# Cross attention over 32 batches: the score matmuls of a step ahead of the maxima matmuls of the next batch

## The diff under test

In the PE program, the two calls at the head of every step change places: the score matmuls of batch `n - 1` are issued first, then the maxima matmuls of batch `n`. The programs of the other engines, all waits and all buffers stay as they are.

```diff
             def slot(n, r4):
                 for s in range(PAIRS):
+                    if live(n - 1):
+                        scores(n - 1, (r4 - 1) % RING, s)
                     if live(n):
                         maxima(n, r4, s)
-                    if live(n - 1):
-                        scores(n - 1, (r4 - 1) % RING, s)
                     if s == 0:
```

## The program it belongs to

```python
Q = (x @ Wq.T + bq)      # x:   (32, 256, 256), 16 heads of 16
K = (ctx @ Wk.T + bk)    # ctx: (32, 256, 256)
V = (ctx @ Wv.T + bv)
scores = einsum('bhqd,bhkd->bhqk', Q, K) / sqrt(16)
attn = softmax(scores, axis=-1)
context = einsum('bhqk,bhkd->bhqd', attn, V)
y = context @ W_o.T + b_o + x
out = (y - mean(y)) / sqrt(var(y) + 1e-5) * gamma + beta
```

## The kernel as it stood

| | before |
|---|---|
| device time, median of 3 runs | 672.79 us (671.55 to 674.44) |
| profiled execution, its time | 670.89 us |
| profiled execution, its span | 669.1 us |
| PE busy | 592.1 us (88%) |
| PE weight loads (PEld) busy | 434.0 us (65%) |
| DVE busy | 502.7 us (75%) |
| ACT busy | 424.9 us (64%) |
| POOL busy | 348.0 us (52%) |
| chain that ended last | PE 67%, DVE 13%, issue 8%, ACT 6% |

### Its profile

How to read it: one execution, slowest core, us unless ns; L and a number is a source line. 1 busy time by engine, 2 the same in 40 slices (tenths; PEclk the granted TensorE clock), 3 DMA queues, 4 the chain that set the end, 5 groups by cost and what they waited for, 6 DMA issues and landing times.

```text
span 669.1 us, 16763 instructions
## 1 busy us (share of the span) xinstructions
PE 592.1 (88%) x6148; PEld 434.0 (65%) x6148; DVE 502.7 (75%) x779; ACT 424.9 (64%) x705; POOL 348.0 (52%) x295
## 2 busy tenths in 40 slices
PE   3258999999999998999999998999989999997772
PEld 3245677777767776777767776777767777765451
DVE  7146788888878887888878887888868888888722
ACT  1105767777666776777666766777657677776660
POOL 6222335555556666455555666455556655423347
PEclk9759999999999999999999999999989999999997
DMA  6943433344544432444444432345443333233111
GB/s 190 210 164 120 148 120 113 129 131 161 163 162 162 145 133 95 129 146 160 163 162 160 140 128 97 129 157 161 163 161 131 131 135 126 94 129 130 35 34 47
DMA packets 59798, 90.17 MB, mean 135 GB/s; under 512 B 4317, under 2 KB 38237, under 8 KB 59597
## 3 DMA queue, kind: packets, MB, share of 16 engines
q1 hardware_dynamic: 59724, 89.05, 41.1%
HBM read 26.68 MB, written 8.39 MB: 52 GB/s over the span
## 4 chain that ended last, share of the span: by engine, by line
PE 67%; DVE 13%; issue 8%; ACT 6%; SPq 2%; POOL 2%; DMA 1%; POOLq 0%; DVEq 0%; ACTq 0%
PE bank_b L242 15%; PE ctx_ps L341 14%; PE max_ps L355 13%; DVE row_max L504 8%; PE bank_a L242 7%; PE score_ps L367 7%; PE bank_b L321 3%; PE bank_a L308 3%; DVE qk_parts L516 2%; PE bank_c L308 2%; PE bank_a L291 2%; DVE qk_parts L519 2%; ACT neg_max L451 2%; ACT probs L469 2%; ACT qk_parts L444 2%
## 5 line engine op out<-in xcount | busy, mean ns | idle before, releaser
L504 DVE TENSOR_REDUCE row_max<-max_ps 128x4 f32<-128x1024 f32 x256 | 312.7, 1221 | 79.1 <-PE max_ps L355 75.6
L469 ACT ACTIVATE probs<-score_ps 128x1024 f32<-128x1024 f32 x256 | 262.1, 1024 | 120.5 <-PE score_ps L367 115.7
L355 PE MATMUL max_ps<-stack 63*128 63x256 f32 x1024 | 131.1, 335 | 45.4 <-DVE row_max L504 20.6
L625 POOL TENSOR_TENSOR xc_hi<-xc_raw,one_col 128x512 fp32r<-128x512 f32 x62 | 65.1, 1050 | 192.1 <-PE bank_c L242 134.0
L355 PEld LDWEIGHTS max_ps<-stack 63*128 63x128 f32 x1024 | 77.7, 188 | 103.9 <-DVE row_max L504 55.4
L341 PE MATMUL ctx_ps<-probs,v_ones 128*32 128x256 f32 x2048 | 137.6, 386 | 1.6 <-ACT probs L469 1.6
L631 POOL TENSOR_TENSOR xc_lo<-xc_raw,xc_hi 128x512 fp32r<-128x512 f32 x62 | 80.7, 1302 | 67.3 <-ACT rstd L464 64.4
L367 PE MATMUL score_ps<-stack 64*128 64x256 f32 x1024 | 103.6, 280 | 3.9 <-ACT probs L469 3.8
L649 POOL TENSOR_SCALAR normed<-z,mean_var,rstd 128x256 f32<-128x256 f32 x64 | 77.7, 1224 | 53.5 <-ACT rstd L464 53.1
L341 PEld LDWEIGHTS ctx_ps<-probs,v_ones 128*32 128x32 f32 x2048 | 53.5, 109 | 46.6 <-issue 14.0
L367 PEld LDWEIGHTS score_ps<-stack 64*128 64x128 f32 x1024 | 79.5, 187 | 5.8 <-issue 3.3
(11 more groups left out here) (65 smaller groups left out, 1021.3 us busy)
## 6 DMA issues: line engine op xcount, KB each, us to landing
stack<-qk_parts SPq DMA_DIRECT2D x96, 512.0 KB, 4.9
xc_raw<-in_x_t SPq DMA_DIRECT2D x32, 256.0 KB, 4.1
xc_raw<-in_c_t SPq DMA_DIRECT2D x32, 256.0 KB, 4.4
x_in<-in_x SPq DMA_DIRECT2D x32, 256.0 KB, 4.2
out<-normed SPq DMA_DIRECT2D x32, 256.0 KB, 4.3
stack<-probs SPq DMA_DIRECT2D x4, 512.0 KB, 10.0
stack<-neg_max SPq DMA_DIRECT2D x128, 8.0 KB
w_raw<-in_w SPq DMA_DIRECT2D x2, 512.0 KB, 5.5
```

The lines of the kernel that those rows point to most:

```text
L355: mm = nc.tensor.matmul(max_ps[:, side, t, :], stack[r4][rows, pl, 0, m, t * P:(t + 1) * P], stack[r4][rows, pl, 1, m, :], start=True, sto ...
L469: nc.scalar.activation(probs[:, p0:p0 + 2].rearrange("p h t s -> p (h t s)"), score_ps[:, :, :, :].rearrange("p e t s -> p (e t s)"), ACT. ...
L504: nc.vector.tensor_reduce(row_max[m][:, :, :, pl].rearrange("p t e -> p e t"), max_ps[:, :, :, :], AX.X, ALU.max).then_inc(max_done, 1)
L625: nc.gpsimd.tensor_tensor(xc_hi[bp][:, a], xc_raw[bp][:, a], one_col[:, :].unsqueeze(2).broadcast_to([P, KT, S]), ALU.mult).then_inc(xc_hi ...
```

## Forecast, written ahead of the run

It took PE to bound the kernel where the change acts. Of 0.24 us gained a batch in step 6, 0.06 is lost in step 5: 32 x 0.18 = 5.8 us off, so 667.0 us, range 661.5 to 673.5 us.

## Measured

Faster: a run takes 2.9% less time than it did.

The changed kernel takes 653.41 us (median of 6 runs, 650.08 to 655.98) against 672.51 us before (median of 6): a ratio of 0.9712, 95% interval 0.9681 to 0.9743, or 19.1 us less. The profiled execution took 653.2 us with a span of 651.4 us, 17.7 us less than the span before.

A forecast was written before the change was run, and what follows sets the result against it.

The forecast's parts named there:

- the mechanism it named: Between projection and maxima matmuls, PE waits for DVE's late release of a buffer; score matmuls moved first fill that gap.
- the most it can give is 32 x 0.24 = 7.7 us: Upper limit of the gain, from filling PE's wait on DVE in each batch: 7.7 us, or 665.1 us.
- Step 6: Maxima matmuls wait for DVE's late reduction; PE loses about 0.24 us a batch, which the 0.24 us of scores fill.
- The other seven exchanges: In the steps other than 6 the order only turns round; distance between maxima matmuls stays the same.
- Step 5: Scores come about 0.1 us late behind ACT's late exponentials; 0.06 us taken off the gain for each batch.
- The way to the other side: Scores meet ACT's late exponentials in steps 0, 1, 5, 7, PE idling 0.1 us each: 677.9 us; slower by over 0.5%: 0.12.

## Looking back

### Why the prediction was wrong

The prediction was faster, 667.0 us with a range down to 661.5; measured were 653.4. The direction and the mechanism it named were right, and explain 7 of 19 us. The main cause, 11 us, it did not see: before the change PE's code was fetched again at each of the five returns of its loop, and after it no longer.

**What was missed: the code at the returns of PE's loop.** In the kernel before, PE stood idle for 1.9 us each time its loop began anew, 9.6 us in five returns, with no wait that the profile shows, and 45 instruction packets of 16 KB, nine for each return, were fetched besides the 19 that the changed kernel needs in all. With the order left as it was and the loop moved by 164 instructions of satisfied waits, the packets and the gaps were gone and the kernel took 661.1 us, 10.9 us less. The step that failed is "the most it can give is 32 x 0.24 = 7.7 us": it took the waits on DVE in one batch for all that could change, and read one batch between two returns, where the gap does not show. It had no term for the returns, though the list of waits of the kernel before has a row for them: PE's maxima matmuls, five idle times of up to 2.1 us with no releaser.

**Why the exchange removed it: by an accident of place.** PE's program is equally long in both kernels, since the exchange only reorders its calls. With the loop of the changed order moved by 64 instructions the gaps came back, and the kernel took 683.8 us, more than before the change; moved by 16 they came back too. With the loop of the old order moved by 240 they were gone, as with 164 and 208; in blocks of 256 instructions, which no run tested by themselves, 240 on is 16 back. So it is not the new order that keeps the code: at this place the changed order lies within 16 instructions of the edge of the stretch in which code is fetched again, and the old one, counted in such blocks, within 16 on the other side; the exchange tips it. What in the exchange tips it stays open: with the scores first in step 0 alone the kernel took 674.2 us, in steps 1 to 7 alone 676.5 us, and the code was fetched again in both. That PE's program, as it reads ahead, asks for the next block before it returns, and so loses the first, fits the nine packets a return, which are more than one missing block, but was only argued.

The Trainium skill (Runtime: NRT & Kernel Launch, section Instruction fetch mechanics) says that each sequencer fetches its code over a DMA queue in 16 KiB blocks, and that a taken branch to a block outside the current window of two waits until that block is fetched. The packets' size agrees (1.05 MB / 64), and so does an idle PE at each return that fetches. The window of two does not: a loop of four batches, 4 x 384 matmuls and weight loads, is six blocks by the page's 256 instructions in one (an estimate), and in the changed kernel five returns were made without a packet, since its 19 packets are about what the program needs once (of 12296 matmuls and weight loads that ran, 5 x 1536 were repeats, and the other 4616 are 18 blocks by the same estimate). The section also gives PE 128 KiB, eight blocks, and that does hold such a loop.

**Step 6: right, and rightly sized.** Before the change, the maxima matmuls of step 6 waited for a late reduction, and the scores now fill that wait: the prediction had 0.24 us a batch, the trace shows 0.22. With the loop at a place without refetching, scores first in step 6 alone took 654.5 us, in all eight steps 654.1, in none 661.1. The other seven exchanges are worth nothing measurable, as the prediction said.

**Step 5: a loss that did not come.** The prediction took off 0.06 us a batch, because the scores of step 5 would come 0.1 us late behind ACT's exponentials. It put 0.2 us between an engine's end and PE's start, a figure that no row shows: in the wait of step 6 itself PE started 0.04 us after DVE's end (309.96 + 1.14 to 311.14), and where scores did wait for ACT, PE started 0.05 to 0.15 us after its end. The exponentials ended 0.13 us before the scores and held nothing up: the scores started when the maxima had started before, 1.31 us after the transposes ahead of them (307.31 to 308.62 before, 301.54 to 302.85 after).

**The way to the other side** was scores that meet late exponentials in four steps, at 677.9 us. It did not happen: from 100 to 560 us the list of waits after the change has no wait of the scores for ACT. The eleven that it has, 11.1 us in all against 3.8 before, lie in the first and last batches, where in turn PE's maxima waited less for DVE. A slower kernel did lie near, by another way, the code: 683.8 us with the same order and its loop moved by 64 instructions.

### What to carry to other kernels

Look at the return of a loop apart from its middle: take one pass with the return in it, and read the idle times for which the profile names no releaser and the packet count of the instruction queue beside them. Where the long engine's code is fetched again at each return, any change of its program, even one that only reorders it, can move the time by more than what it was made for (here from 653 to 684 us with one order), so compare orders at places of the loop where neither fetches again. And a wait that ends late is worth filling only in the step that has it: one exchange out of eight gave the whole gain of the order.

### What the runs showed of the hardware

- Code fetched again costs more than its gap. After two gaps of 1.49 and 1.92 us in one return of the changed kernel moved by 64 instructions, PE's granted clock was 0.50 from 186 to 190 us (the 1.2 GHz level of 1.2 and 2.4), and a projection took 2.86 us in place of 1.61. The five batches with a return took about 6 us longer there, where PE idled 3.7. In the kernel before, with one gap of 1.74 to 2.11 us each, the clock fell behind one return of five.
- A satisfied wait is not free on PE: 240 instructions of two waits each left it idle for 24.1 us, 208 for 20.6, about 0.1 us for each instruction.
